# Factors and offsets of three layer norms moved into copies and weights; residuals prepared beside them

### Which function is being tuned?

```python
def reference(x, ...):                 # x: (8, 56, 56, 64) f32
    x = _L0_conv_ref(x, ...)           # non-local attention, with residual
    x = _L1_conv_ref(x, ...)           # triangle attention, ends in a layer norm
    x = _L2_conv_ref(x, ...)           # four graph layers, projection, layer norm
    x = _L3_conv_ref(x, ...)           # Fourier mixing, with residual
    return x

# triangle attention, its end
h = layer_norm(x + attn_out, g_agg, be_agg)
h = layer_norm(jax.nn.relu(h @ W1 + b1) @ W2 + b2 + h, g_out, be_out)

# graph stage: each layer reads the normed nodes; the last norm is over the projection
layers = [(wqkv1, a1, g1, b1, edge_skel), (wqkv2, a2, g2, b2, edge_cay), ...]
for w, a, g, b, e in layers:
    xc = _ln(_gat(xc, w, a, e[0], e[1]), g, b)      # _gat: softplus(q[src] + k[dst]), scores, x + values
    outs.append(xc[:, :, :-N_ADD])
return _ln(jnp.concatenate(outs, axis=-1) @ proj_w.T + proj_b, gp, bp)

# Fourier stage
bias = x
xf = jnp.fft.rfft2(x, axes=(1, 2), norm='ortho')
...                                                  # two dense layers on part of the frequencies, softshrink
return jnp.fft.irfft2(full, s=(H, W), axes=(1, 2), norm='ortho') + bias
```

### What does the change do?

The inner norm of the triangle stage ends with the scaling by the reciprocal root. Its factor and offset are applied by ScalarE in the copy of the turned tokens that feeds the hidden layer, and, for the residual, by VectorE in two passes after the norm (the offset is added to the bias b2 beforehand). The outer norm also ends with the scaling; its factor and offset join those of the graph layers, so that the first graph layer has scaled weights, a shift and factored copies as the other three have. The shift matmuls move ahead of the idle columns, and GpSimd scales the weights ahead of its clears. The last norm of the graph stage ends with the scaling too. Its factor is applied to the frequencies, in the copies after the transform along the height; its offset, which touches only frequency zero along the width, is made by two matmuls at the stage's head and added there. The residual of the Fourier stage is made on GpSimd from the unfactored tokens. The number of loads at the program's start changes by two.

```diff
@@ -968,7 +968,7 @@
                     act.wait_ge(hT_mm, c + 1)
-                    act.activation(hT[0:C, a * TT:b * TT], ps[0:C, c % 2, 0:(b - a) * TT], ACT.Copy).then_inc(hT_out, 1)
+                    act.activation(hT[0:C, a * TT:b * TT], ps[0:C, c % 2, 0:(b - a) * TT], ACT.Identity, bias=agg[0:C, 1:2], scale=agg[0:C, 0:1]).then_inc(hT_out, 1)
                     if c > cs[0]:
@@ -1092,7 +1092,7 @@
...
-            def scaled(src, dst, gain, half_, n):
+            def scaled(src, dst, half_, n):
@@ -1104,11 +1104,7 @@
                 dve.wait_ge(ln, steps)
-                step(dve.tensor_tensor(src[:, ts, :], src[:, ts, :], stat[:, 3, ts].unsqueeze(2).broadcast_to([P, T2, C]), ALU.mult))
-                dve.wait_ge(ln, steps)
-                step(dve.tensor_tensor(src[:, ts, :], src[:, ts, :], rows[:, gain, :].unsqueeze(1).broadcast_to([P, T2, C]), ALU.mult))
-                dve.wait_ge(ln, steps)
-                return dve.tensor_tensor(dst, src[:, ts, :], rows[:, gain + 1, :].unsqueeze(1).broadcast_to([P, T2, C]), ALU.add)
+                return dve.tensor_tensor(dst, src[:, ts, :], stat[:, 3, ts].unsqueeze(2).broadcast_to([P, T2, C]), ALU.mult)
@@ -1122,10 +1118,12 @@
             for half_ in range(2):
-                scaled(h1, h1[:, HALVES[half_], :], 1, half_, 0).then_inc(h_ready, 1)
+                scaled(h1, h1[:, HALVES[half_], :], half_, 0).then_inc(h_ready, 1)
             for half_, ts in enumerate(HALVES):
                 dve.wait_ge(h_ready, half_ + 1)
-                step(dve.tensor_tensor(t0[:, ts, :], h1[:, ts, :], rows[:, 0, :].unsqueeze(1).broadcast_to([P, T2, C]), ALU.add))
+                step(dve.tensor_tensor(t0[:, ts, :], h1[:, ts, :], rows[:, 1, :].unsqueeze(1).broadcast_to([P, T2, C]), ALU.mult))
+                dve.wait_ge(ln, steps)
+                step(dve.tensor_tensor(t0[:, ts, :], t0[:, ts, :], rows[:, 0, :].unsqueeze(1).broadcast_to([P, T2, C]), ALU.add))
             dve.wait_ge(ln, steps)
@@ -1133,9 +1131,9 @@
                 spread(t0, h2, half_)
-            scaled(h2, X[:, 0], 3, 0, 1).then_inc(out_ready, 1)
+            scaled(h2, X[:, 0], 0, 1).then_inc(out_ready, 1)
             variance(1, 1)
-            scaled(h2, X[:, 1], 3, 1, 1).then_inc(out_ready, 1)
+            scaled(h2, X[:, 1], 1, 1).then_inc(out_ready, 1)
@@ -1168,10 +1166,9 @@
                 plain.append((k["wo"][r:r + DK, :, :], w("Wo")[s * HH * DK:(s + 1) * HH * DK, :].rearrange("(p d) c -> d p c", d=DK)))
-        for n_, name in enumerate(("b2", "g_agg", "be_agg", "g_out", "be_out")):
-
-            for r in ((0, P),) if n_ < 3 else ((0, W), (64, W)):
-                plain.append((k["rows"][r[0]:r[0] + r[1], n_, :], w(name).unsqueeze(0).broadcast_to([r[1], C])))
+        for n_, name in enumerate(("b2", "g_agg", "be_agg")):
+            plain.append((k["rows"][:, n_, :], w(name).unsqueeze(0).broadcast_to([P, C])))
+        plain += [(k["agg"][0:C, n_:n_ + 1], w(name).unsqueeze(1)) for n_, name in enumerate(("g_agg", "be_agg"))]
         for dst, src in plain:
@@ -1190,6 +1187,7 @@
         dve.tensor_tensor(k["smask"][:, :], k["mask"][:, 0:HH], k["mask"][:, HH:2 * HH], ALU.add).then_inc(made, 1)
+        dve.tensor_tensor(k["rows"][:, 0, :], k["rows"][:, 0, :], k["rows"][:, 2, :], ALU.add)
         dve.wait_ge(made, 2)
@@ -1267,8 +1265,8 @@
...
-        gain_of = lambda l: affine[:, 0, l - 1:l]
-        offset_of = lambda l: affine[:, 1, l - 1:l]
+        gain_of = lambda l: affine[:, 0, l:l + 1]
+        offset_of = lambda l: affine[:, 1, l:l + 1]
@@ -1364,8 +1362,8 @@
                 wait(z_done, base + d - 1)
-                if l == 1 and k == 0 and d == 0:
-                    wait(weights_scaled, L - 1)
+                if k == 0 and d == 0:
+                    wait(weights_scaled, l + 1)
                 if k == 0 and d < 2:
@@ -1387,10 +1385,10 @@
                     gather(l, 0, 0)
+                    if l == 0:
+                        shifts()
                     wait(cent, (l - 1) * STREAMS + 1)
                     idle(Z_BANKS[0], 5)
-                if l == 0 and k == 0:
-                    shifts()
                 for d in range(ND[l]):
@@ -1465,7 +1463,7 @@
...
-                for l in range(1, L):
+                for l in range(L):
                     mm = pe.matmul(ps[:, SCORE_BANK, l:l + 1], wqk_[:, l, :], offset_of(l), start=True, stop=True)
@@ -1512,21 +1510,22 @@
             act.wait_ge(shift_mm, 1)
-            act.activation(shift[:, 0, 1:L], ps[:, SCORE_BANK, 1:L], ACT.Copy).then_inc(shift_out, 1)
-            act.activation(shift[:, 1, 1:L], ps[:, SCORE_BANK, 1:L], ACT.Copy, scale=-1.0).then_inc(shift_out, 1)
+            act.activation(shift[:, 0, :], ps[:, SCORE_BANK, 0:L], ACT.Copy).then_inc(shift_out, 1)
+            act.activation(shift[:, 1, :], ps[:, SCORE_BANK, 0:L], ACT.Copy, scale=-1.0).then_inc(shift_out, 1)
             act.wait_ge(shift_out, 2)
-            act.wait_ge(cleared, NCLEAR)
...
                 to, turned = xT[:, l, k, 4 * j:4 * j + n, :], ps[:, GATHER_BANK if l == L else TURN_BANK, 0:P * n].rearrange("p (m n) -> p m n", n=P)
-                ins = act.activation(to, turned, ACT.Identity, bias=offset_of(l), scale=gain_of(l)) if l else act.activation(to, turned, ACT.Copy)
+                ins = act.activation(to, turned, ACT.Identity, bias=offset_of(l), scale=gain_of(l))
                 ins.then_inc(xT_out, 1)
...
+                if l == 0 and k == 0:
+                    act.wait_ge(cleared, NCLEAR)
                 for j, (s_, t0, n) in enumerate(TURNS[l]):
@@ -1550,7 +1549,7 @@
                         act.wait_ge(z_done, base + d - 1)
-                    act.activation(t, ps[:, Z_BANKS[d % 2]:Z_BANKS[d % 2] + 2, 0:cw(l, d)], ACT.Abs, bias=shift[:, 0, l:l + 1] if l else 0.0).then_inc(az_done, 1)
+                    act.activation(t, ps[:, Z_BANKS[d % 2]:Z_BANKS[d % 2] + 2, 0:cw(l, d)], ACT.Abs, bias=shift[:, 0, l:l + 1]).then_inc(az_done, 1)
                     act.wait_ge(az_done, base + d + 1)
@@ -1605,11 +1604,11 @@
...
+            pool.wait_ge(shift_mm, 1)
+            for l in range(L):
+                pool.tensor_scalar(wqk_[:, l, :], wqk_[:, l, :], gain_of(l), None, ALU.mult).then_inc(weights_scaled, 1)
             pool.memset(sT[:, :, :, :, :], 1e-10).then_inc(cleared, 1)
             pool.memset(msg[:, :, :, :, :], 0.0).then_inc(cleared, 1)
-            pool.wait_ge(shift_mm, 1)
-            for l in range(1, L):
-                pool.tensor_scalar(wqk_[:, l, :], wqk_[:, l, :], gain_of(l), None, ALU.mult).then_inc(weights_scaled, 1)
@@ -1653,7 +1652,7 @@
                     dve.wait_ge(lnz_done, base + d + 1)
-                    dve.scalar_tensor_tensor(z[:, d % ZR, :, 0:cw(l, d)], ps[:, Z_BANKS[d % 2]:Z_BANKS[d % 2] + 2, 0:cw(l, d)], shift[:, 1, l:l + 1] if l else 0.0, az[:, d % 2, :, 0:cw(l, d)], ALU.max, ALU.add).then_inc(z_done, 1)
+                    dve.scalar_tensor_tensor(z[:, d % ZR, :, 0:cw(l, d)], ps[:, Z_BANKS[d % 2]:Z_BANKS[d % 2] + 2, 0:cw(l, d)], shift[:, 1, l:l + 1], az[:, d % 2, :, 0:cw(l, d)], ALU.max, ALU.add).then_inc(z_done, 1)
@@ -1731,8 +1730,6 @@
                 step(dve.tensor_tensor(yn[:, k, :, :], yn[:, k, :, :], each(k, 3), ALU.mult))
-                for n, op in ((1, ALU.mult), (2, ALU.add)):
-                    step(dve.tensor_tensor(yn[:, k, :, :], yn[:, k, :, :], rows[:, n, :].unsqueeze(1).broadcast_to([P, T2, C]), op))
@@ -1931,6 +1929,8 @@
         clipped, shrunk = sem("clipped"), sem("shrunk")
+        ones, flat = sb("ones", [ROW, ROW]), sb("flat", [P, KH])
+        ones_made, flat_mm, flat_made, flat_added, whole = (sem(n) for n in ("ones_made", "flat_mm", "flat_made", "flat_added", "whole"))
         block = ctx.enter_context(nc.Block())
@@ -1960,7 +1960,14 @@
...
+            pe.wait_ge(ones_made, 1)
+            for lo, part in ((LO, "h_real"), (HI, "h_imag")):
+                mm = pe.matmul(ps[lo:lo + C, BANKS - 1, 0:KH], ones[:, :], tabs(part, slice(0, ROW)), start=True, stop=True)
+            mm.then_inc(flat_mm, 1)
+
             for j in range(C // W_C):
+                if j == BANKS - 1:
+                    pe.wait_ge(flat_made, 1)
                 at = bank("along_w", j)
@@ -2028,7 +2036,11 @@
                 if name == "along_h":
-                    copy(S[:, KWS[0] * j:KWS[0] * j + KWS[j], :], at[:, 0:KWS[j] * KH].rearrange("p (a b) -> p a b", b=KH))
+                    if e == "dve":
+                        engine.wait_ge(out_by["act"], copied("act", FIRST[name] + 1))
+                        engine.wait_ge(flat_made, 1)
+                        engine.tensor_tensor(S[:, 0, :], S[:, 0, :], flat[:, :], ALU.add).then_inc(flat_added, 1)
+                    times(S[:, KWS[0] * j:KWS[0] * j + KWS[j], :], at[:, 0:KWS[j] * KH].rearrange("p (a b) -> p a b", b=KH), gain).then_inc(out_by[e], 1)
                 if name == "turn":
@@ -2055,17 +2067,22 @@
                 if name == "back_w":
+                    if j == 0:
```

(36 more changed lines are left out.)

### What does the profiler show before the change?

One profiled execution on the slowest core, in us unless ns is written; L12 is line 12 of the kernel. 1 busy time (PEld: TensorE's weight loads), 2 busy tenths in 40 slices (PEclk: granted clock), 3 DMA queues, 4 the chain that ended last, 5 costly groups with the idle time before them and its releaser, 6 DMA issues. The chain is left out here.

```text
span 785.9 us, 16744 instructions; the slowest of 8 cores (779.4 to 785.9 us)
## 1 busy us (share of the span) xinstructions
PE 646.1 (82%) x7134; PEld 372.6 (47%) x7134; DVE 491.0 (62%) x739; ACT 337.0 (43%) x666; POOL 255.7 (33%) x178
## 2 busy tenths in 40 slices
PE   8999999999997888899866628787787887793684
PEld 4533433444335667666643415443443443472652
DVE  3836666656566786989983763376374376366325
ACT  3145445444553538666612323427616147412123
POOL 5066675686682001888860002020001020000200
PEclk9969999999997899999998768999999899998658
DMA  3200000000000000000000000000000000000001
GB/s 73 61 15 3 1 1 3 1 1 2 1 1 1 1 2 2 3 3 4 3 3 1 0 1 2 0 2 1 1 2 1 1 1 1 1 1 1 2 1 42
DMA packets 13621, 4.75 MB, mean 6 GB/s; under 512 B 11693, under 2 KB 13549, under 8 KB 13549
## 3 DMA queue, kind: packets, MB, share of 16 engines
q1 hardware_dynamic: 12973, 3.41, 2.1%
q10 hardware_dynamic: 576, 0.28, 0.2%
HBM read 2.89 MB, written 0.80 MB: 5 GB/s over the span
## 5 line engine op out<-in xcount | busy, mean ns | idle before, releaser
L409 DVE TENSOR_REDUCE nl_part<-nl_banks 112x1 f32<-112x448 f32 x196 | 111.5, 617 | 64.4 <-PE nl_banks L218 63.5
L475 POOL TENSOR_TENSOR nl_added<-nl_added,nl_probs 128x448 f32<-128x448 f32 x112 | 127.1, 1135 | 46.0 <-DVE nl_nmax_cols L423 26.0
L380 ACT ACTIVATE nl_probs<-nl_banks 128x448 f32<-128x448 f32 (+1 forms) x175 | 85.8, 542 | 90.6 <-PE nl_banks L270 90.6
L218 PE MATMUL nl_banks<-nl_phi,nl_theta 32*112 32x448 f32 x392 | 115.4, 590 | 1.7 <-DVE nl_part L409 1.7
L261 PE MATMUL nl_banks<-nl_theta,nl_phi 32*128 32x448 f32 x350 | 92.9, 589 | 0.0
L986 POOL TENSOR_TENSOR nodes<-tri_area,tri_v2s 128x1792 f32<-128x1792 f32 x20 | 79.9, 4036 | 15.5 <-ACT tri_area L824 8.8
L986 DVE TENSOR_TENSOR tri_area<-tri_area,tri_banks 128x1792 f32<-128x1792 f32 x36 | 71.0, 2012 | 3.8 <-ACT tri_banks L890 2.2
L1617 POOL TENSOR_TENSOR gat_sq<-tokens 128x896 f32<-128x896 f32 x3 | 5.0, 1679 | 147.2 <-DVE tokens L1710 147.2
L218 PEld LDWEIGHTS nl_banks<-nl_phi,nl_theta 32*112 32x112 f32 x392 | 37.3, 174 | 25.5 <-DVE nl_part L409 18.3
L261 PEld LDWEIGHTS nl_banks<-nl_theta,nl_phi 32*128 32x128 f32 x350 | 30.9, 190 | 37.8 <-ACT nl_probs L380 30.2
L767 PE MATMUL tri_banks<-tri_area,tri_v1s 128*16 128x112 f32 x1152 | 35.4, 264 | 12.1 <-DVE tri_area L986 12.0
(11 more groups left out here) (253 smaller groups left out, 1186.9 us busy)
## 6 DMA issues: line engine op xcount, KB each, us to landing
out_dram<-fft_Y SPq DMA_DIRECT2D x8, 98.0 KB
gat_wvp<-in_graph_wvp_dram SPq DMA_DIRECT2D x2, 192.0 KB
nl_x_in<-in_x_dram SPq DMA_DIRECT2D x1, 320.0 KB
nl_x_in<-in_x_dram SPq DMA_DIRECT2D x1, 304.0 KB
nl_x_in<-in_x_dram SPq DMA_DIRECT2D x2, 128.0 KB, 4.3
gat_wqk<-in_graph_wqk_dram SPq DMA_DIRECT2D x1, 256.0 KB
fft_tab<-in_dft_dram SPq DMA_DIRECT2D x1, 146.0 KB, 2.1
nl_w_both<-in_nonlocal_w_both_dram ACTq DMA_DIRECT2D x1, 128.0 KB, 3.6
```

What stands on the lines that cost most here:

```text
L218: mm = pe.matmul(bank[0:TT, 0:NQ], projected[THETA][r:r + D, q:q + TT], projected[PHI][r:r + D, kc * NQ:(kc + 1) * NQ], start=True, stop=True)
L380: act.activation(probs[0:KT[m], i % PROBS, :], ps[0:KT[m], S_BANKS[i % 4], 0:NQ], ACT.Exp).then_inc(probs_ready, 1)
L409: dve.tensor_reduce(part[:, t, kc:kc + 1], ps[0:TT, BANK[n], 0:NQ], AX.X, ALU.max).then_inc(dve_out, 1)
L475: pool.tensor_tensor(to, probs[:, tile_of(c, 0) % PROBS, :] if m == 1 else to, probs[:, tile_of(c, m) % PROBS, :], ALU.add).then_inc(adds_ ...
```

### How fast was the old version?

| | |
|---|---|
| time, median of 3 runs | 791.06 us (790.33 to 813.94) |
| time of the profiled execution | 788.38 us |
| its span on the slowest core (3) | 785.9 us |
| spans of the 8 cores | 779.4 to 785.9 us |
| TensorE busy | 646.1 us, 82% of the span |
| VectorE busy | 491.0 us, 62% |
| ScalarE busy | 337.0 us, 43% |
| GpSimd busy | 255.7 us, 33% |
| inner and outer norm of the triangle stage | about 425 to 471 us of the span |
| graph stage | about 471.8 to 732 us |
| Fourier stage | 732.5 to 785.9 us |
| granted TensorE clock, 434 to 442 us / 471 to 483 us / 731 to 743 us | 0.52 / 0.80 / 0.68 of full speed |

### What was predicted before the run?

No engine was taken to bound the time, but VectorE's dependent norm passes ahead of TensorE's first matmuls; 11.2 us removed and 3.8 us added gave net 7.4 us off 791.06, so 783.6 us, range 779.5 to 788.0 us.

### Did it help?

The kernel now needs 1.3% less time.

The changed kernel took 783.88 us (median of 7 runs) against 790.61 us of the kernel before on the same chip. Two of the seven runs of either kernel were slower than its others and are left out of the ratios and spans of this document; the other five of the changed kernel have a median of 779.8 us. The ratio of the two times is 0.9871, with a 95% interval of 0.9837 to 0.9905: 1.3% faster, or 10.2 us. The time is that of the slowest of eight cores. Over all cores and runs the middle span is 770.6 us for the changed kernel and 782.0 us for the one before (measured beside the first experiments), which is 11.4 us less. In the two profiles the middle last start of an instruction is at 770.7 and 781.9 us. So a gain of 7.4 us was forecast and one of 10 to 11 us came.

What follows compares the result with a forecast made beforehand.

Steps and rivals of the forecast that it cites:

- The forecast sum of 11.2 us removed: VectorE norm passes off the chain: 2.2 us ahead of the hidden layer, 4.5 ahead of the gather, 4.5 before Fourier.
- the residual's extra passes: Triangle stage: two extra passes rebuilding the residual have time, since TensorE works several us before VectorE is needed.
- GpSimd's four passes: Fourier stage: the residual made on GpSimd was said to have 40 us to hide.
- The work added: Sum of all added costs across the triangle, graph and Fourier stages: 3.8 us.
- Copies with factor and offset: ScalarE copies feeding the hidden layer: 0.19 us more each, some three per half on the path, about 1 us.
- The start of the graph stage: Shift matmuls straight behind the cold gather, with one more pair and at the lower clock: about 1 us added.
- The first graph layer: Factored copies on its turned nodes and a bias on its absolute values: about 0.9 us added.
- The Fourier stage's head and the small addition: A memset and two matmuls at the head, a small addition and factor between steps: about 0.9 us added.
- The strongest rival named in the prediction: Lower clock longer in both stages, waits costlier, removed passes partly covered: 794 us; no chance of its own given.

Runs made afterwards that it cites:

- the first experiments: The earlier of six follow-up kernels; the kernel before had a middle span of 782.0 us there, and 782.25 us beside the last two, on another chip.
- eight kernels: The kernel before (782.0 us middle span), the changed kernel (770.6 us) and the six follow-up kernels.

### Why was the prediction right in sign and main cause, and short by 3 to 4 us?

The main cause of the measured gain is what was forecast: full-width VectorE passes that stood between two stretches of TensorE's work were taken off the chain. The idle time of TensorE ahead of the hidden layer fell from 11.88 to 9.63 us, ahead of the first gather from 14.08 to 9.57 us, and ahead of the Fourier stage from 15.02 to 10.72 us, 11.1 us in all. With factors and offsets simply left out of the kernel before, the ways that hold the last two of these waits, from the first transpose of the hidden layer to the gather and from the last transpose of the nodes to the Fourier stage, got 5.1 and 4.5 us shorter, so the passes were on the chain in full. The forecast sum of 11.2 us removed is confirmed; the residual's extra passes hid behind TensorE, as said, and GpSimd's four passes ended at 739.5 us, long before the first addition at 766.2 us.

The work added was put at 3.8 us. In parts:

- Copies with factor and offset, put at 0.19 us more each and 1 us on the path of the hidden layer. They took 770 ns for 64x512 elements where a plain one had taken 585, and the changed kernel needed 0.7 us more from the first transpose to the gather than one without factors and offsets. Near enough. By the Trainium skill's page "ScalarE: Activation LUTs" (What ACT_TABLE_LOAD costs) each operand that is a pointer to a column of scales or biases adds about 93 ns; the trace agrees, with 763 against 578 ns for two.
- The start of the graph stage, put at 1 us: it measured 1.5 us. The shift matmuls took 1.86 instead of 0.72 us, as they now run at half the clock straight behind the gather. Put behind the idle columns again, they gave 1.0 us of that back (6.3 instead of 7.3 us from gather to queries and keys), and on five of the eight cores the full clock came 4.6 us behind the gather instead of 8.0. The term was mis-sized, its cause was right.
- The first graph layer, put at 0.9 us for copies and a bias: the way through the four layers' queries and keys grew by 1.9 us, all of it in the first layer, which went from 57.1 to 59.0 us. Most of that is the clock. In the kernel before six cores had 3.4 us at half the clock in this layer and took 57.1 us; the other two had none and took 55.6 us, so 3.4 us at half cost 1.5 us. The changed kernel has 6.8 us at half on all eight cores. That leaves about 0.3 us for the copies and the bias. The term was mis-sized, and the clock's 1.5 us were not in the sum.
- The Fourier stage's head and the small addition, put at 0.9 us: 0.6 us from the last transpose to the first transform (13.94 against 13.39 us without the head) and 0.3 us in the transform along the height. Right.

The step that failed is one that was not there: the prediction took the clock of the Fourier stage as given. That stage got 4.0 us shorter, where the added work alone would make it 0.3 us longer. Its transform along the width took 9.7 instead of 10.9 us and its dense layers 6.7 instead of 9.0 us, because the full clock came back 3.4 us behind the first matmul and stayed, where it had come after 6 us and gone again at 13 us; the last 0.5 us are the final additions on VectorE. The dense matmuls, the same work in both kernels, took 517 instead of 908 ns each.

The clock also helped in the hidden layer. The stretch at half the clock there lasted 13.7 us on all eight cores of before. In the changed kernel it lasted 10.2 us on six cores, with 30.5 us from the first transpose to the gather, and 13.7 us on two, with 31.4 us. Between these cores the clock makes 0.9 us; by the kernel with factors and offsets left out, where this way got 5.1 us shorter and the four passes were put at 4.5, it makes 0.6 us.

Added up: 11.2 us removed, 4.7 added outside the Fourier stage (0.7 + 1.5 + 1.9 + 0.6), 4.0 gained inside it and some 0.6 to 0.9 in the hidden layer make 11.1 to 11.4 us, against 11.3 us between the middle ends of the two profiles.

Was the clock gain caused by less idling, or by the new matmuls at the stage's head? Neither. With one more VectorE pass of 1.1 us ahead of the stage, and all else as in the changed kernel, the clock came back only after 5.7 to 5.8 us on all eight cores and the stage took 49.8 instead of 46.9 us. With three more passes TensorE idled longer still, 14.1 us, and the clock came back after 3.4 to 3.6 us on all cores, with a stage of 46.9 us. The two kernels had the same middle span (median over cores and runs), 773.95 us: two passes, 2.2 us of work, cost nothing. What decides is the moment of the first matmul after the drop of the clock, its fall to half while TensorE idles ahead of the stage. Over all eight kernels, starts 6.6 to 6.9 us and 10.1 to 10.2 us after the drop had the full clock back within 3.7 us, and starts at 7.5 to 8.0 us and 10.9 to 11.2 us only after 5.7 us or more. Two of the 64 cores stand apart, with starts 11.9 and 12.8 us after the drop and the full clock after 5.1 and 4.3 us. Counted from the drop and not from the start, the full clock came back after 10.2, 13.7 or 17.1 us on all 64 cores, these two among them. The Trainium skill's page "TensorE: Matmul & The Clock Gate" (Part 1: The HAM clock gate) says that the window in which activity is judged runs freely, so that the number of matmuls at the lower clock varies with the phase. By that rule, the same work can start well or badly for no reason of its own; the traces agree, with 49.8 and 46.9 us for the same stage behind one and three more passes. Here the start lay at nearly the same distance from the drop on nearly all cores of a kernel, so a gain of 3.5 us repeated from core to core.

The strongest rival named in the prediction, reordered starts that keep TensorE at its lower clock and end at 794 us, was right for the graph stage (1.5 + 1.9 us given back there, most of it by the clock) and wrong for the Fourier stage, where the clock went the other way; its 794 us had no sum behind it. That the time on record, 783.6 us, lies so near the 783.88 us measured is luck: the gain forecast was 0.9% or 7.4 us, and the one measured 1.3% by the ratio, 0.9871, or 10.2 us, and 11.4 us by the spans. Of what the sum did not hold, the clock took 1.5 us in the first graph layer and gave some 3.5 us in the Fourier stage and 0.6 to 0.9 us in the hidden layer.

What stays open: why the clock drops at 13 us into a busy Fourier stage after a bad start was not tried. And the trace of the kernel without the passes had up to 24 us at half the clock in the graph layers, against 13.7 us before, with the same work, and took 2.5 us longer there; that it is the moment of their start too is argued, not shown.

### What carries over to other kernels?

Count the dependent passes that stand between the last matmul of one stage and the first of the next: each full-width one here cost its whole 1.1 us, and a factor and offset moved into a copy on ScalarE cost 0.19 us in each such copy. Then read the granted clock in the stages behind the change, core by core, before crediting or blaming the edit: a start 1.1 us later cost 2.9 us of clock here and one of 3.4 us cost nothing. To tell work from clock, add idle passes of different lengths ahead of the stage, and compare stage by stage, not by the total.

### What did the runs show of the hardware that was not expected?

- The time is not monotonic in the work. Leaving the passes out and adding nothing took 776.85 us in the middle span, and leaving them out and adding their replacement took 770.6 us. The two were measured apart, and the intervals of their ratios to the kernel before (0.9902 and 0.9871) overlap, so the difference of the whole is not certain; that of the Fourier stage, 53.2 against 46.9 us, is plain in the traces.
- The clock fell while TensorE was busy for 4.87 of 5.80 us, and stayed at half for 13.7 us or, on two of the eight cores, 20.5 us.
- The place of the shift matmuls, which are one column wide, changed more than their own time: with the shift matmuls ahead, the full clock came 8.0 us behind the gather on six cores; with them behind, 4.6 us on five and 12.3 to 12.5 us on three.
- The last additions of the Fourier stage, 128x448 elements from PSUM plus a buffer, took 1120 ns (median of four) in the kernel before and 932 ns in the changed one. The second operand is not the reason: it is the tokens in the kernel before and the output buffer in the changed one, but with the whole Fourier stage put back as before and the rest of the change kept, it is the tokens again and the additions took 929 ns. Of the eight kernels the two whose table of factors has its old size have the slow additions, and the six with the longer table the fast ones; whether the place of the buffers in memory makes the difference was not tried. The rows (min, median and max ns), first the kernel before, then the one with the Fourier stage put back, then the changed one:

```profile
L2059 DVE TENSOR_TENSOR fft_Y<-fft_banks,tokens x4: 1092/1120/1155, 777.8 to 781.4; 128x448 f32<-128x448 f32 x4
...
L2058 DVE TENSOR_TENSOR fft_Y<-fft_banks,tokens x4: 904/929/954, 779.0 to 782.1; 128x448 f32<-128x448 f32 x4
...
L2073 DVE TENSOR_TENSOR fft_Y<-fft_banks,fft_Y x4: 904/932/959, 766.2 to 769.4; 128x448 f32<-128x448 f32 x4
```
